# First FFN on its f32 weights, narrow sequences at both ends, one pass for two norms in a fused macaron block

## The diff under test

The first FFN of tile 0 (sequence -1) uses the f32 weights as they land, one f32 matmul for each gate or up product, and the splits of the weights move to half steps 26 and later, one each two half steps. Sequences whose tiles fill one half compute that half alone; the steady order stays for sequences 1 to 14, and the others get orders of their own: 27 jobs in 66 half steps (`narrow`), or one job each two half steps where no recurrent step runs (`packed`). The steps keep their half steps: layer 0 from 26, layer 1 from 177. In the stage ahead of layer 0, the two norms that follow each other are folded into one scale of the first norm's moments (`rstd_twice`). The copy of the residual goes, with four buffers for it in place of two, and the semaphore of the stores becomes one for each output buffer. A first activation with Silu stands at the start of ScalarE.

```diff
+STEP0 = (26, 177)
...
+def ffn_a_at(d):
+    return (-166, 20)[d] if d < 2 else HALVES * (d - 2) + 90
+
+
+def ffn_b_at(d):
+    return HALVES * (d + 2) + 55
...
-    dve=["stats_x", "moments_x", "y", "stats_y", "moments_y", "normed"],
-    pool=["eps_x", "rstd_x", "biased", "eps_y", "rstd_y", "gate", "saved"],
+    dve=["stats", "moments", "normed", "y"],
+    pool=["scaled", "rstd_twice", "eps", "rstd", "biased", "gate"],
...
+        def halves(w):
+            return [(h, d) for h, d in (("a", w + 1), ("b", w - 3)) if 0 <= d < TILES]
...
+        def narrow(first, length):
+
+            at = {}
+                for n, p in enumerate(PIECES):
+                    at[p, j] = first + int((j + n / 6) * length / JOBS)
+                at["da", j] = at["db", j] = first + int((j + 2.5) * length / JOBS)
...
-        def wide(win, w, e):
-
-            n = win.static + w
-            return 0 <= n <= TILES or n == TILES + 1 and e < FFNS // 2 + 1
...
+        def packed(first):
+
+            at = {}
+            for j in range(JOBS):
+                for p in PIECES:
+                    at[p, j] = first + 2 * j
+                at["da", j] = at["db", j] = first + 2 * (j + BEHIND)
+            return at
+
+        def sequence(w):
+            if w == -1:
+                return packed(ffn_a_at(0) + 16)
+            if w == 0:
+                return narrow(40, 66)
+            if w < TILES - 1:
+                return {pj: k + HALVES * w for pj, k in steady.items()}
+            if w == TILES + 2:
+                return packed(ffn_b_at(TILES - 1) + 16)
+            first = ffn_b_at(w - 3) + 17 if w > TILES - 1 else HALVES * w + JOB0 + 12
+            return narrow(first, 66)
+
+        steady = paced()
...
+        def acc_at(w, e, h):
+
+            k = place[w]["db", e * CHUNKS + CHUNKS - 1] + ACCUMULATE[h]
+            if w in (-1, TILES + 2) and e in (1, 2):
+                k = max(k, place[w]["g0", 0] + 23 + e)
+            return k
...
+        def splits_at(K, first):
+
+            n, odd = divmod(K - first, 2)
+            if not odd and 0 <= n < 2 * FFNS:
+                yield n // 2, n % 2
+
+        HI_AT, LO_AT = STEP0[0], STEP0[0] + 2
...
-                    sp.wait_ge(out_stored, win.count(32, d, 0))
...
+            def store(d):
+                sp.wait_ge(acc_done["b"], FFNS * (d + 1))
+                for s in range(SEQS):
+                    sp.dma_start(out[s, bass.ds(d * STEPS, STEPS), :], acc_b[d % 2][s:TOK:SEQS, :])\
+                      .then_inc(out_stored[d % 2], 16)
...
+            def rstd_twice(d):
+
+
+                pool.wait_ge(in1.sem["dve"], in1.past("dve", "moments", d))
+                pool.tensor_scalar(ve["xx"][:], mv["x"][:, 1:2], 1.0 + EPS, EPS * EPS, ALU.mult, ALU.add)\
+                    .then_inc(in1.sem["pool"], 1)
+                pool.wait_ge(in1.sem["pool"], in1.past("pool", "scaled", d))
+                pool.tensor_tensor(rs["xx"][:], ve["xx"][:], minus_half[:], ALU.pow).then_inc(in1.sem["pool"], 1)
...
+            act.wait_ge(consts_dve, 2)
+            act.activation(warm[:], ones[:, 0:1], ACT.Silu)
+
+            def split_high(e, g):
...
+                for e, g in splits_at(K, HI_AT):
+                    split_high(e, g)
...
+                    act.wait_ge(gu_ready, JOBS * (w + 1) + j + 1)
+                    act.activation(silu[j % RING][0:n, c], gu[j % RING][0:n, 0, c], ACT.Silu,
+                                   scale=1.0 if w < 0 else UNSCALE).then_inc(silu_ready, 1)
...
-                if k == BASE_P0 + 7:
-                    dve.wait_ge(in1.sem["pool"], in1.past(win, "pool", "rstd_x", d))
-                    normalise(y0, acc_a[win.parity(d)], "x").then_inc(in1.sem["dve"], 1)
-                if k == BASE_P0 + 8:
-                    dve.wait_ge(in1.sem["dve"], in1.past(win, "dve", "y", d))
-                    dve.bn_stats(st["y0"][:], y0[:]).then_inc(in1.sem["dve"], 1)
-                if k == BASE_P0 + 9:
-                    dve.wait_ge(in1.sem["dve"], in1.past(win, "dve", "stats_y", d))
-                    dve.bn_aggr(mv["y0"][:], st["y0"][:]).then_inc(in1.sem["dve"], 1)
-                if k == BASE_P0 + 13:
-                    dve.wait_ge(in1.sem["pool"], in1.past(win, "pool", "rstd_y", d))
-                    normalise(xn[0], y0, "y0").then_inc(in1.sem["dve"], 1)
...
+                if k == 8:
+                    dve.wait_ge(in1.sem["pool"], in1.past("pool", "rstd_twice", d))
+                    normalise(xn[0], acc_a[d % 4], "x", "xx").then_inc(in1.sem["dve"], 1)
+                if k == 9:
+                    dve.wait_ge(in1.sem["pool"], in1.past("pool", "rstd", d))
+                    normalise(y0, acc_a[d % 4], "x", "x").then_inc(in1.sem["dve"], 1)
...
-                        dve.wait_ge(out_stored, win.count(32, d, 0))
+                if e == 0 and h == "b":
+                    dve.wait_ge(out_stored[d % 2], 32 * (d // 2))
...
+                if w == -1 and p:
+                    return
...
+                bank = gu[j % RING][0:n, g, c]
+                if w == -1:
+                    mm = pe.matmul(bank, w32[g][:, rows[j]], fT["a"][:], start=(g == 0), stop=True,
+                                   skip_group_check=True)
+                else:
+                    part, low = ((w_hi, 0), (w_hi, 1), (w_lo, 0))[p]
+                    mm = pe.matmul(bank, part[g][:, rows[j]], xs[w % 2][:, low, c],
+                                   start=(g == 0 and p == 0), stop=(p == 2), skip_group_check=True)
+                if g == 1 and (p == 2 or w == -1):
                     mm.then_inc(gu_ready, 1)
```

More of the change, by code:

```diff
@@ L48, with in1_at, in2_at, join_at @@
 UNSCALE = 1.0 / (X_SCALE * W_SCALE)
+RING = 3
+BEHIND = 2
+PIECES = ("g0", "g1", "g2", "u0", "u1", "u2")
+STEP0 = (26, 177)
+JOB0 = -18
+SILU = 1
+MULTIPLY = dict(a=2, b=3)
+ACCUMULATE = dict(a=1, b=2)
+def in1_at(d):
+    return HALVES * d
+def in2_at(d):
+    return HALVES * (d + 1) + 27
+def join_at(d):
+    return HALVES * (d + 2) + 50
+def ffn_a_at(d):
+    return (-166, 20)[d] if d < 2 else HALVES * (d - 2) + 90
+def ffn_b_at(d):
+    return HALVES * (d + 2) + 55
 IN1 = dict(
-    dve=["stats_x", "moments_x", "y", "stats_y", "moments_y", "normed"],
-    pool=["eps_x", "rstd_x", "biased", "eps_y", "rstd_y", "gate", "saved"],
+    dve=["stats", "moments", "normed", "y"],
+    pool=["scaled", "rstd_twice", "eps", "rstd", "biased", "gate"],
     pe=["turned", "projected"],
@@ L57 @@
 IN2 = dict(
-    dve=["y", "stats_y", "moments_y", "normed"],
-    pool=["biased", "eps_y", "rstd_y", "gate"],
+    dve=["y", "stats", "moments", "normed"],
+    pool=["biased", "eps", "rstd", "gate"],
     pe=["read_out", "turned", "projected"],
@@ L68 @@
     pe=["turned", "logits"],
[L69 to L93, removed]
+    act=["full", "high", "logits_copied"])
 class Stage:
@@ L100, in __init__, with past @@
         self.steps, self.sem = steps, sems
-    def past(self, win, eng, step, d):
+    def past(self, eng, step, d):
         steps = self.steps[eng]
-        return win.count(len(steps), d, steps.index(step) + 1)
+        return max(len(steps) * d + steps.index(step) + 1, 0)
 def macaron(nc, x, ln_g, ln_b, w_in, b_in, b_vh, b_h_row, w_h, w_out, b_out, gate_w, expert_gate,
@@ L168, in macaron @@
         xaT = [sb(f"xaT{l}", [P, TOK]) for l in range(LAYERS)]
[L169 to L172, removed]
+        stages = ("x", "y1", "fa", "fb")
+        st = {s: sb(f"st_{s}", [TOK, 6]) for s in stages}
+        mv = {s: sb(f"mv_{s}", [TOK, 2]) for s in stages}
+        ve = {s: sb(f"ve_{s}", [TOK, 1]) for s in stages + ("xx",)}
+        rs = {s: sb(f"rs_{s}", [TOK, 1]) for s in stages + ("xx",)}
         fn = {h: sb(f"fn_{h}", [TOK, P]) for h in "ab"}
@@ L193, in macaron @@
         x_loaded = sem("x_loaded")
-        out_stored = sem("out_stored")
+        out_stored = [sem(f"out_stored{q}") for q in range(2)]
         consts_dve = sem("consts_dve")
         consts_pool = sem("consts_pool")
-        POOL_CONSTS = 18
+        POOL_EARLY, POOL_CONSTS = 5, 13
         hi_made = sem("hi_made")
@@ L215, in macaron, with rnn_step, tiles_at, span @@
         block = ctx.enter_context(nc.Block())
[L217 to L226, removed]
+        def rnn_step(K):
+            l = K % 2
+            d, k = divmod(K - STEP0[l], HALVES)
+            return (l, d, k // 2) if 0 <= d < TILES else None
+        def tiles_at(K, at):
+            for d in range(TILES):
+                if 0 <= K - at(d) < 45:
+                    yield d, K - at(d)
+        def halves(w):
+            return [(h, d) for h, d in (("a", w + 1), ("b", w - 3)) if 0 <= d < TILES]
+        def span(on):
+            return slice(0 if on[0][0] == "a" else TOK, 2 * TOK if on[-1][0] == "b" else TOK)
         def stages_units():
             units = [0.0] * HALVES
-            for base in (BASE_P0 + 15, BASE_P1 + 12):
+            for base in (15, 27 + 12):
                 for k, u in ((base, 1), (base + 3, 2), (base + 4, 2), (base + 5, 2)):
```

(218 more changed lines are left out.)

526 lines of the change are left out of this document (172 added, 354 removed).

## The computation

```python
x = x + 0.5 * ffn(layernorm(x))
x = x + attn(layernorm(x))          # attn: two layers; each normalises its input once more
x = x + 0.5 * ffn(layernorm(x))

def step(h, uv_t):                  # 1024 of them in each layer, one after the other
    u_t, v_t = uv_t
    gate = sigmoid(u_t)
    cand = tanh(v_t + h @ W_h.T + b_h)
    h_new = gate * cand + (1.0 - gate) * h
    return (h_new, h_new @ W_out.T + b_out)
# layer: out = x + ys
# ffn:   shared(x) + sum over 8 experts of comb[:, e] * (silu(x@gw.T) * (x@uw.T)) @ dw.T
```

## The kernel as it stood

| | us |
|---|---|
| median of 3 runs | 1073.41 |
| lowest of them | 1071.42 |
| the profiled execution's own time | 1068.83 |
| its span, first to last instruction | 1067.0 |
| TensorE matmuls (PE) busy | 1039.5 |
| VectorE (DVE) busy | 671.4 |
| ScalarE (ACT) busy | 520.6 |
| GpSimd (POOL) busy | 235.5 |

### One profiled run, no edit

How to read it: one execution, slowest core, us unless ns; L and a number is a source line. 1 busy time by engine, 2 the same in 40 slices (tenths; PEclk the granted TensorE clock), 3 DMA queues, 4 the chain that set the end, 5 groups by cost and what they waited for, 6 DMA issues and landing times.

```text
span 1067.0 us, 27406 instructions
## 1 busy us (share of the span) xinstructions
PE 1039.5 (97%) x9748; PEld 951.6 (89%) x9748; DVE 671.4 (63%) x3768; ACT 520.6 (49%) x2768; POOL 235.5 (22%) x582
## 2 busy tenths in 40 slices
PE   5899999999999999999999999999999999999998
PEld 4777899999999999999999999999999999998777
DVE  4534455667676777677676767677767766554335
ACT  4323454555555555555555555555555554443333
POOL 4202021313122222222131312222222211110110
PEclk9989999999999999999999999999999999999999
DMA  7000000000000000000000000000000000000000
GB/s 213 5 1 4 1 4 2 5 2 5 3 2 6 2 7 2 7 2 7 2 6 2 7 2 2 6 2 6 2 7 2 4 2 4 2 4 2 3 2 6
DMA packets 11677, 9.39 MB, mean 9 GB/s; under 512 B 1970, under 2 KB 10516, under 8 KB 11540
## 3 DMA queue, kind: packets, MB, share of 16 engines
q1 hardware_dynamic: 11540, 7.63, 2.5%
HBM read 6.58 MB, written 1.05 MB: 7 GB/s over the span
## 4 chain that ended last, share of the span: by engine, by line
PE 93%; DVE 2%; ACT 1%; POOL 1%; issue 1%; DMA 0%; SPq 0%; POOLq 0%; DVEq 0%; ACTq 0%
PE gu L830 34%; PE zb L875 33%; PE dn L852 21%; PE zb L786 1%; DVE hist L729 1%; ACT hist L545 1%; PE zb L772 1%; PE zb L778 1%; PE zb L775 1%; PE zb L796 1%; PE zb L769 1%; DVE w_lo L678 0%; PE zb L801 0%; DVE hidden L687 0%; DMA out<-acc_b 0%
## 5 line engine op out<-in xcount | busy, mean ns | idle before, releaser
L875 PEld LDWEIGHTS zb<-hist,wh 128*128 128x128 f32 x4096 | 613.8, 189 | 81.7 <-DVE hist L729 41.4
L875 PE MATMUL zb<-hist,wh 128*128 128x2 f32 x4096 | 647.1, 228 | 6.4 <-DVE hist L729 2.3
L545 ACT ACTIVATE hist<-zb 128x4 f32<-128x4 f32 x2048 | 359.4, 175 | 493.1 <-PE zb L875 473.1
L729 DVE TENSOR_TENSOR_SCAN hist<-gates,hist 128x8 f32<-128x8 f32 x2048 | 361.5, 177 | 354.1 <-ACT hist L545 307.3
L830 PE MATMUL gu<-xs,w_hi 128*128 128x256 f16 (+3 forms) x2160 | 480.3, 269 | 4.9 <-DVE w_lo L678 4.5
L852 PE MATMUL dn<-wd,hidden 128*128 128x128 f32 (+1 forms) x2028 | 397.2, 278 | 3.6 <-DVE hidden L687 3.4
L852 PEld LDWEIGHTS dn<-wd,hidden 128*128 128x128 f32 (+1 forms) x2028 | 307.1, 191 | 7.0 <-DVE hidden L687 5.0
L830 PE MATMUL gu<-xs,w_lo 128*128 128x256 f16 (+3 forms) x1080 | 288.5, 270 | 0.0
L830 PEld LDWEIGHTS gu<-xs,w_hi 128*128 128x128 f16 (+1 forms) x2160 | 268.7, 140 | 7.2 <-issue 5.9
L687 DVE SCALAR_TENSOR_TENSOR hidden<-gu,silu 128x128 f32<-128x128 f32 (+1 forms) x864 | 238.0, 276 | 18.6 <-ACT silu L552 17.9
L552 ACT ACTIVATE silu<-gu 128x256 f32<-128x256 f32 (+1 forms) x540 | 180.5, 334 | 38.1 <-PE gu L830 37.1
(11 more groups left out here) (106 smaller groups left out, 475.9 us busy)
## 6 DMA issues: line engine op xcount, KB each, us to landing
w<-expert_gate SPq DMA_DIRECT2D x4, 352.0 KB, 6.3
w<-expert_up SPq DMA_DIRECT2D x4, 352.0 KB, 6.9
x<-x SPq DMA_DIRECT2D x32, 32.0 KB, 2.1
wd<-expert_down SPq DMA_DIRECT2D x4, 256.0 KB, 6.2
out<-acc_b SPq DMA_DIRECT2D x32, 32.0 KB, 1.9
wd<-expert_down SPq DMA_DIRECT2D x2, 192.0 KB, 7.2
wi<-w_in SPq DMA_DIRECT2D x1, 256.0 KB
w<-shared_gate SPq DMA_DIRECT2D x1, 176.0 KB, 2.4
```

The lines of the kernel that those rows point to most:

```text
L545: act.activation(hist[l][win.parity(pd)][:, SEQS * pt:SEQS * (pt + 1), 3:5], z.unsqueeze(2).to_broadcast([P, SEQS, 2]), ACT.Tanh, scale=-1.0)\
L729: dve.tensor_tensor_scan(out=at_step(hist[l][q], t)[:, 0:8], data0=at_step(gates[l][q], t)[:, 0:8], data1=at_step(hist[l][win.parity(pd)], ...
L875: pe.matmul(z, wh[:, l, :], hist[l][win.parity(pd)][:, SEQS * pt:SEQS * (pt + 1), 2], start=False, stop=True, skip_group_check=True).then_ ...
```

## On the chip

Change in run time: +54.3%.

The changed kernel takes 1654.03 us (1653.6 to 1655.28) where the kernel before takes 1071.83 (1071.42 to 1073.41): 1.543 times as long, with a 95% interval of 1.540 to 1.546. Left out of all comparisons are the executions that were slow at a mean clock of 0.53 to 0.57 of full speed, of which no trace was kept: 6 of 18 of the kernel before (1636.69 to 1640.31 us), one of four of the changed kernel with its head padded again (1660.5) and two of four of the kernel before without sequence 0's padding (1647.24 and 1648.64), so the padding makes the full clock likely and not certain.

A forecast was written before the change was run, and what follows sets the result against it. TensorE's queue bounds the kernel while both layers run, the matmul-tanh-scan loop where one runs alone. Savings of 16, 6 and 9 us sum to 31, less about 4 for the clock: from 1073 to 1046 us, between 1035 and 1060.

The forecast's parts named there:

- The head: Start of the kernel: f32 first FFN ends near 27 us, step 0 moves from 50.96 to about 34: 16 us saved.
- The tail: Last tile's FFN, started at 1038 us, ends near 1053 instead of 1064: 9 us saved with a little waiting.
- The two-layer stretch: Where both layers run: some 360 of 1897 half steps beside narrow sequences fall from 0.447 to about 0.43 us, 6 us saved.
- The slack: Where both layers run beside narrow sequences: TensorE's queue has time to spare, so a half step falls to about 0.43 us.
- The clock: Near both ends, TensorE thinly used for tens of microseconds: a lower clock costs about 4 us, taken back from the gain.
- My strongest case against the gain: Single-layer stretches (about 130 us) and last FFN at low clock without padding: 20 us and more lost, ending near 1062.

## Review

### Why the prediction was wrong

I forecast 1046 us; the changed kernel took 1654.03. The work was forecast well, the clock was not.

- **The head.** I expected the first FFN on f32 weights and the folded norm to bring the first step from 51 to about 34 us, 16 saved. The first recurrent matmul starts at 34.77, and the first scan 15.1 us earlier than before. Right in the sum, less so in its terms: the first FFN ended at 29.24 us and not near 27, the norm and the way to the first step took 5.5 us and not 6, and the 50.96 that I took for the first step was the second (the first starts at 50.20).
- **The tail.** I expected 9 us less. From the last scan to the end it is 27.5 us instead of 35.0, 7.5 less, although the last FFN began at half clock. Right in kind and nearly in size.
- **The two-layer stretch.** I expected its pace to fall from 0.447 to about 0.43 us for a half step beside narrow sequences, 6 us in all. The whole stretch ran at half clock, 0.742 us a half step on average (1408 us for 1897 scans). The slack was there at that clock: 0.638 us beside narrow sequences (94 scans from 140 to 200 us) against 0.750 beside full ones (400 scans from 300 to 600 us). What it is worth at full clock stayed untested.
- **The clock, the step that failed.** I had seen the granted clock of before at 0.66 between 60 and 70 us, took it for a dip that passes, and took back 4 us. My strongest case against the gain put the loss at 20 us, because it let the low clock reach only the one-layer stretches and the last FFN. The stretches with recurrent steps took 608 us more than before: 559 while both layers ran, 25 and 24 in those with one layer. I never asked what ended the dip. It was the wide matmuls of the sequence beside it, which the change takes out.

The main cause is the lost padding. The kernel before computed 256 columns in sequences 0 to 2 and 15 to 17 (17 in part), where only 128 had data. With that padding alone taken out of the kernel before, and nothing else changed, it took 1635.14 us (all four executions within 1634.88 to 1636.43); with the padding put back everywhere in the changed kernel, and its tail in the old order, it took 1065.82, level with the kernel before (0.998, interval 0.994 to 1.002). The mechanism has three parts, each seen in the granted clock:

- The clock falls where FFN matmuls grow thin. In the changed kernel it fell at 32 us, after TensorE had stood nearly idle from 29.2 to 31.7. That hole was my first theory, and it fell: with the hole filled by useless matmuls the clock dropped at 46 us instead, beside the narrow sequence 0, and the time was 1647.72.
- With one layer's steps, wide sequences lift it again (at 47.7 us when the padding of the head was put back; at 67.4 us in the kernel before), narrow ones don't: with the padding of sequence 0 alone taken out of the kernel before, the clock stayed at half from 52 to 106 us, where the next, padded sequence lifted it.
- With both layers' steps the FFN beside them lifts nothing. From 140 to 1400 us of the changed kernel TensorE was shown as busy at every moment, and the clock stayed at 0.50. The same stretch holds a high clock: 64 dense matmuls of no use, put into it at half step 400, lifted the clock at 272 us, it stayed at 1.00 until 959 us, and the whole kernel took 1210.34 us.

So the time hangs on the clock with which the two-layer stretch is entered; the changed kernel lost it 96 us earlier, at 32 us, and had nothing left in between that lifts it. The Trainium skill's page "TensorE: Matmul & The Clock Gate" says in Part 1 that the gate has two levels, 1.2 and 2.4 GHz, that the throttled state is the default and that activity releases it. The trace agrees on the two levels, 0.50 and 1.00, and on the release by dense matmuls at 272 us; a throttled start it doesn't show, since the first 4 us of the changed kernel, without any matmul, stand at 1.00. The same page advises, under "Why this matters for your kernels", to keep TensorE continuously busy to reach the full clock. By the records' busy time that wasn't enough here: 100 us of 100 busy between 800 and 900 us, at 0.50.

What stays open: why wide matmuls lift the clock beside one layer's steps and not beside two; no run here shows it. Open too is whether the orders of the change can be kept with the clock up, by padding that costs less: with all padding back nothing of the gain at the ends could be measured, and nothing cheaper was tried there. The runs do not separate the padding's gate and up products from its down products either.

### What to carry to other kernels

Work that computes nothing may be what holds the clock. Before taking padding out of a TensorE-bound kernel, look at each fall of the granted clock in the trace, ask what ended it, and check whether the change removes that; price a fall by the longest stretch that can't lift the clock again, not by the length of the dip. Here 4 us were set aside for stretches that then took 608 us more, and a burst of 64 useless matmuls won 444 us back.

### What the runs showed of the hardware

- A stretch can hold either clock. With both layers and wide sequences the half step took 0.450 us at 1.00 (300 us, 667 scans, after the burst) and 0.750 us at 0.50 (300 us, 400 scans, in the changed kernel without it), in the same order of instructions.
- A full row of busy time says nothing of the clock. From 800 to 900 us matmuls were busy for 100.00 us and weight loads for 98.22, at 0.50. Before the fall at 959 us in the run with the burst, matmuls were also shown busy for 90% or more of each microsecond, but 15 of the 21 records from 955.9 us on were recurrent steps with 2 columns. Ask which matmuls ran, not only how busy the row is.
- The loop of a step with one layer is only 23% longer at half clock when its matmuls find the queue free: 1.06 us from one scan to the next at 0.50 with nothing else on TensorE (35.60 to 36.66 us), against 0.86 at 1.00 with FFN matmuls in its gaps (1028.57 to 1029.43 us in the kernel before). Queued behind narrow FFN work at half clock it is slower, 23 scans in 30 us from 60 to 90 us, 1.30 us.
